# Queries put into compact rows ahead of time and picked by a one-hot matmul, with the softmax steps of two supers interleaved on VectorE

### Which function is being tuned?

```python
Q = (x @ Wq.T + bq).reshape(-1, 8, 32)      # K and V likewise
src, tgt = edges[:, 0], edges[:, 1]
scores = einsum('ehd,egd->ehg', Q[src], K[tgt]) / sqrt(32)
attn = softmax(scores, axis=-1)
msg = einsum('ehg,egd->ehd', attn, V[tgt]).reshape(-1, 256) + edge_emb[edge_types]
messages = segment_sum(msg @ Wo.T + bo, src, num_segments=6250)
out = layernorm(x + messages)               # over 128 features
```

### What does the change do?

The q table is gone. In stage 2 GpSimd scatters each projected tile's q rows into `q_rows`, ordered by the rank of their source among the sources that have edges; a scatter waits for the one before it, and the rows are first filled with zeros. The q rows of a super then lie in one window of 128 rows. In stage 3 SyncE loads that window and a row of block positions with two plain DMAs, VectorE builds a one-hot matrix, and TensorE multiplies the two into PSUM, from where q is transposed. GpSimd's gather of q and the load of its indices are gone. In VectorE's body the order of the softmax steps of two supers changes too: the subtraction of the maximum comes before the weights `at`, and both transposes of k come last.

```diff
 # stage 2, GpSimd
+                for t in range(NT):
+                    gp.wait_ge(qkv_copied, t + 1)
+                    if t >= 1:
+                        gp.wait_ge(rows_put, 16 * t)
+                        gp.sem_inc(rows_free, 1)
+                    gp.indirect_dma_start(out=q_rows, out_offset=bass.IndirectOffsetOnAxis(ap=node_put[:, t:t + 1].bitcast(U32), axis=0),
+                                          in_=qkv[:, t % 2, 0:HD], in_offset=None, bounds_check=TROWS - 1,
+                                          oob_is_err=False).then_inc(rows_put, 16)
 # stage 2, ScalarE
-                        act.wait_ge(qkv_out[par], 32 * (t // 2) if isinstance(t, int) else 16 * (t - par))
+                        act.wait_ge(qkv_out[par], 16 * (t // 2) if isinstance(t, int) else 8 * (t - par))
+                        act.wait_ge(rows_free, t - 1)
 # stage 3, SyncE
+                def load_q(s, k):
+                    if late(s, 2):
+                        sp.wait_ge(q_made, s - 1)
+                        sp.sem_inc(pass_sp, 1)
+                    at = sp.value_load(window_at[0:1, bass.ds(s, 1)], min_val=0, max_val=NT * P)
+                    sp.dma_start(q_win[:, k % 2, :], q_rows[bass.ds(at, P), :]).then_inc(q_in[k % 2], 16)
+                    sp.dma_start(pos_row[:, k % 2, :], head_pos[bass.ds(s * P, P)].unsqueeze(0)
+                                 .to_broadcast([P, P])).then_inc(q_in[k % 2], 16)
 # stage 3, GpSimd
-                    if late(s, 2):
-                        gp.wait_ge(q_turned, s - 1)
-                        gp.sem_inc(pass_pool, 1)
-                    gp.indirect_dma_start(out=qg[:, k % 2, :], out_offset=None, in_=q_tab,
-                                          in_offset=bass.IndirectOffsetOnAxis(ap=blk_src[:, k:k + 1].bitcast(U32), axis=0),
-                                          bounds_check=N - 1, oob_is_err=False).then_inc(q_in[k % 2], 16)
 # stage 3, TensorE, between sum_blocks(s - 3) and values(s - 2)
+                def take_q(i, k, s):
+                    pe.wait_ge(taker_built, s + 1)
+                    pe.wait_ge(q_in[k % 2], uses(i, k, 2, 32))
+                    if late(s, 2):
+                        pe.wait_ge(q_turned, s - 1)
+                    pe.matmul(pq[:, k % 2, 0:HD], taker[:, k % 2, :], q_win[:, k % 2, :], start=True, stop=True).then_inc(q_made, 1)
 # stage 3, VectorE, after the transpose of q
+                    if has(s + 2):
+                        dve.tensor_scalar(taker[:, c % 2, :], pos_row[:, c % 2, :], part_f[:, 0:1], None, ALU.is_equal).then_inc(taker_built, 1)
```

More of the change, by code:

```diff
@@ L82, in sem @@
             return ctx.enter_context(nc.semaphore(name))
-        q_tab = nc.dram_tensor("q_tab", [NT * P, HD], FP32).ap()
         kv_tab = nc.dram_tensor("kv_tab", [NT * P, 2 * HD], FP32).ap()
         slot_dst = nc.dram_tensor("slot_dst", [P * W], I32).ap()
-        head_src = nc.dram_tensor("head_src", [P * W // SLOTS], I32).ap()
+        head_pos = nc.dram_tensor("head_pos", [P * W // SLOTS], FP32).ap()
+        q_rows = nc.dram_tensor("q_rows", [TROWS, HD], FP32).ap()
         sums = nc.dram_tensor("sums", [TROWS, ROW], FP32).ap()
@@ L104, in build @@
         node_row = sb("node_row", [P, NT], I32)
+        node_put = sb("node_put", [P, NT], I32)
         turned_row = sb("turned_row", [P, P])
@@ L120, in build @@
         qd = sb("qd", [P, 2, TPS * BPT, 4 * H])
-        qg = sb("qg", [P, 2, HD])
         c0 = ctx.enter_context(ExitStack())
@@ L146, in build @@
             scan = sb("scan", [P, NT], FP32, c1)
+            put = sb("put", [P, NT], FP32, c1)
+            beyond = sb("beyond", [P, 1], FP32, c1)
             prefix = c1.enter_context(nc.psum_tensor("prefix", [P, 2, 512], FP32))
@@ L263, in _ @@
                 link(dve.tensor_tensor(scan[:, :], scan[:, :], prefix[:, 0, 0:NT], ALU.add))
+                link(dve.tensor_scalar(beyond[:, :], part_f[:, :], float(WINDOW_ROWS), None, ALU.add))
+                link(dve.tensor_scalar(put[:, :], scan[:, :], beyond[:, 0:1], None, ALU.subtract))
+                link(dve.tensor_tensor(put[:, :], put[:, :], busy[:, :], ALU.mult))
+                link(dve.tensor_scalar(node_put[:, :], put[:, :], beyond[:, 0:1], None, ALU.add))
                 link(dve.tensor_scalar(scan[:, :], scan[:, :], float(SPARE_ROW), None, ALU.subtract))
@@ L288, in build @@
             pos = sb("pos", [P, 2, P], FP32, c2)
+            pos_n = sb("pos_n", [P, 2, P], FP32, c2)
             lead = sb("lead", [P, 2], FP32, c2)
@@ L312, in build @@
             qkv_out = [sem("qkv_out0"), sem("qkv_out1")]
+            rows_put, rows_free = sem("rows_put"), sem("rows_free")
             turn_side = (0, 0, 0, 1, 1, 1)
@@ L325, in store_qkv @@
                     sp.sem_inc(pass_sp, 1)
-                    sp.dma_start(q_tab[bass.ds(t * P, P), :], qkv[:, par, 0:HD]).then_inc(qkv_out[par], 16)
                     sp.dma_start(kv_tab[bass.ds(t * P, P), :], qkv[:, par, HD:]).then_inc(qkv_out[par], 16)
@@ L347, in _ @@
                     store_qkv(t, t % 2)
-                sp.wait_ge(qkv_out[0], 32 * (NT // 2 + 1))
-                sp.wait_ge(qkv_out[1], 32 * (NT // 2))
+                sp.wait_ge(qkv_out[0], 16 * (NT // 2 + 1))
+                sp.wait_ge(qkv_out[1], 16 * (NT // 2))
                 sp.wait_ge(decoded, 1)
-                sp.dma_start(head_src.rearrange("(p s) -> p s", p=P), heads[:, :]).then_inc(order_out, 16)
+                sp.dma_start(slot_dst.rearrange("(p s) -> p s", p=P), place[:, :]).then_inc(order_out, 16)
                 sp.wait_ge(decoded, 2)
-                sp.dma_start(slot_dst.rearrange("(p s) -> p s", p=P), place[:, :]).then_inc(order_out, 16)
-                sp.wait_ge(decoded, 3)
                 with nc.allow_non_contiguous_dma(reason="256 elements, once"):
                     sp.dma_start(window_tab.rearrange("(p h) -> p h", h=2), start_i[:, :]).then_inc(starts_out, 16)
+                sp.wait_ge(decoded, 3)
+                sp.dma_start(head_pos.rearrange("(p s) -> p s", p=P), pos_n[:, :, :].rearrange("p h b -> p (h b)")).then_inc(order_out, 16)
                 sp.wait_ge(starts_out, 16)
@@ L364, in _ @@
                 gp.memset(xin[:, :, :].rearrange("p a b -> p (a b)"), 0.0).then_inc(pads_set, 1)
+                gp.wait_ge(inits_out, 48)
+                for t in range(NT):
[6 more added lines that the diff above has]
+                                          oob_is_err=False).then_inc(rows_put, 16)
+                gp.wait_ge(rows_put, 16 * NT)
+                gp.sem_inc(rows_free, 1)
             @block.tensor
@@ L457, in _ @@
                               zero[:, :].unsqueeze(1).to_broadcast([P, nfull, ROW])).then_inc(inits_out, 16)
+                act.dma_start(q_rows[0:nfull * P, :].rearrange("(t p) d -> p t d", p=P),
+                              zero[:, 0:HD].unsqueeze(1).to_broadcast([P, nfull, HD])).then_inc(inits_out, 16)
                 act.dma_start(firsts.rearrange("(t p) d -> p t d", p=P),
@@ L490, in _ @@
                                zero_1[:, 0:1].to_broadcast([P, 2 * TPS * BPT * 4 * H]), ACT.Copy)
-                act.activation(qg[:, :, :].rearrange("p a b -> p (a b)"),
-                               zero_1[:, 0:1].to_broadcast([P, 2 * HD]), ACT.Copy)
                 for n in range(TURNS):
@@ L497, in _ @@
                         act.activation(keys[:, 1 - at, 512 * bank:512 * bank + 512], turn_ps[:, bank, :], ACT.Copy).then_inc(moved, 1)
-                act.wait_ge(inits_out, 32)
+                act.wait_ge(inits_out, 48)
                 act.wait_ge(kinds_counted, 1)
@@ L610, in _ @@
                 done_i = keys[:, side[0], :].bitcast(I32)
-                dve.tensor_scalar(heads[:, :], done_i.rearrange("p (n o) -> p n o", o=SLOTS)[:, :, 0], ROW_SHIFT, DST_MASK,
-                                  ALU.logical_shift_right, ALU.bitwise_and).then_inc(decoded, 1)
+                link(dve.tensor_scalar(heads[:, :], done_i.rearrange("p (n o) -> p n o", o=SLOTS)[:, :, 0], ROW_SHIFT, DST_MASK,
+                                       ALU.logical_shift_right, ALU.bitwise_and))
                 dve.tensor_scalar(place[:, :].rearrange("p (a r j) -> p a r j", r=32, j=TPS),
@@ L615, in _ @@
                                   ALU.bitwise_and).then_inc(decoded, 1)
-                dve.wait_ge(decoded, 1)
                 link(dve.memset(ones_row[:, :], 1.0))
@@ L632, in _ @@
                 for h in range(2):
+                    last = dve.tensor_scalar(pos_n[:, h, :], by_super[:, h, :], start_f[:, h:h + 1], None, ALU.subtract)
+                link(last)
+                dve.sem_inc(decoded, 1)
+                for h in range(2):
                     for half in range(2):
-                        last = dve.tensor_scalar(pos[:, h, :].rearrange("p (i f q b) -> p f i q b", i=BT, f=2, q=4)[:, half],
-                                                 by_super[:, h, :].rearrange("p (q f i b) -> p f i q b", q=4, f=2, i=BT)[:, half],
```

(70 more changed lines are left out.)

### What does the profiler show before the change?

One profiled execution on the slowest core, in us unless ns is written; L12 is line 12 of the kernel. 1 busy time (PEld: TensorE's weight loads), 2 busy tenths in 40 slices (PEclk: granted clock), 3 DMA queues, 4 the chain that ended last, 5 costly groups with the idle time before them and its releaser, 6 DMA issues. The chain is left out here.

```text
span 3773.0 us, 127757 instructions
## 1 busy us (share of the span) xinstructions
PE 2337.1 (62%) x49027; PEld 2006.6 (53%) x49027; DVE 2711.7 (72%) x4077; ACT 1790.2 (47%) x5251; POOL 2284.6 (61%) x2218
## 2 busy tenths in 40 slices
PE   8986011366665666666666666666666676666668
PEld 7943011365555555555555555555555565555546
DVE  8899988576766676677676677667677676777713
ACT  0024000555555565555555555555555555565512
POOL 0000000677777777777777777777777777777723
PEclk9998555677877787877777778778778877888765
DMA  1053000688888888888888888888888888843332
GB/s 35 0 199 118 0 0 13 163 228 226 227 220 220 221 226 218 223 220 226 219 225 219 226 222 222 222 227 227 221 223 227 226 226 218 227 88 59 59 89 78
DMA packets 369650, 653.79 MB, mean 173 GB/s; under 512 B 156138, under 2 KB 220441, under 8 KB 369068
## 3 DMA queue, kind: packets, MB, share of 16 engines
q0 software_dynamic: 167168, 445.45, 44.3%
q1 hardware_dynamic: 195212, 193.76, 18.7%
q10 hardware_dynamic: 6816, 7.38, 0.6%
HBM read 550.48 MB, written 64.85 MB: 163 GB/s over the span
## 5 line engine op out<-in xcount | busy, mean ns | idle before, releaser
L792 POOL DMA_INDIRECT kv<-kv_tab,slot_idx x1912 | 1972.4, 1032 | 607.9 <-issue 553.8
L885 PE MATMUL po<-ad,kv 128*32 128x128 f32 x30592 | 1304.7, 349 | 791.4 <-DMA ad<-at 790.4
L885 PEld LDWEIGHTS po<-ad,kv 128*32 128x32 f32 x30592 | 1237.7, 145 | 896.7 <-issue 891.9
L828 ACT ACTIVATE ex<-sx 32x128 f32<-32x128 f32 x3824 | 1175.1, 307 | 1000.6 <-DVE sx L1004 875.0
L940 DVE STREAM_TRANSPOSE kt<-kv 128x1024 f32<-128x1024 f32 x478 | 589.2, 1233 | 93.4 <-PE ps L869 52.1
L869 PE MATMUL ps<-kt,qd 128*32 128x64 f32 x15296 | 442.0, 231 | 247.8 <-issue 157.9
L784 POOL DMA_INDIRECT qg<-q_tab,blk_src x239 | 252.0, 1054 | 558.4 <-DMA blk_src<-head_src 485.9
L951 DVE STREAM_TRANSPOSE mt<-po 128x256 f32<-128x256 f32 x239 | 106.5, 446 | 590.2 <-PE po L885 557.5
L869 PEld LDWEIGHTS ps<-kt,qd 128*32 128x32 f32 x15296 | 336.5, 114 | 345.1 <-issue 326.7
L813 ACT ACTIVATE qd<-qt 32x256 f32<-32x256 f32 x956 | 395.8, 414 | 108.1 <-DVE qt L933 67.1
L972 DVE TENSOR_REDUCE den<-ex 128x64 f32<-128x512 f32 x239 | 250.4, 1048 | 157.6 <-ACT ex L828 125.5
(11 more groups left out here) (175 smaller groups left out, 1560.8 us busy)
## 6 DMA issues: line engine op xcount, KB each, us to landing
ad<-at SPq DMA_DIRECT2D x1912, 64.0 KB
sums<-summed SPq DMA_DIRECT2D x239, 136.0 KB
kv<-kv_tab,slot_idx POOLq DMA_INDIRECT x1912
kv_tab<-qkv SPq DMA_DIRECT2D x49, 256.0 KB, 2.0
sums<-zero ACTq DMA_DIRECT2D x1, 6936.0 KB, 21.8
q_tab<-qkv SPq DMA_DIRECT2D x49, 128.0 KB, 1.7
qg<-q_tab,blk_src POOLq DMA_INDIRECT x239
firsts<-summed SPq DMA_DIRECT2D x239, 1.1 KB
```

The source lines that it names most:

```text
L792: gp.indirect_dma_start(out=kv[:, r, j, :], out_offset=None, in_=kv_tab, in_offset=bass.IndirectOffsetOnAxis(ap=slot_idx[:, k, j:j + 1].bi ...
L828: last = act.activation(ex[32 * q:32 * q + 32, k % 2, :, :, :].rearrange("p (f i) g h -> p i f g h", i=BT)[:, x], sx[32 * x:32 * x + 32, k ...
L885: last = pe.matmul(po[32 * x:32 * x + 32, k % 2, P * half:P * half + P], kv[:, k % RING, j, HD + g * DH:HD + (g + 1) * DH], ad[:, k % 2, : ...
```

### How fast was the old version?

| what | value |
|---|---|
| time, median of 3 runs | 3772.03 us (3768.39 to 3793.76) |
| time of the profiled execution | 3774.78 us |
| span of the profiled execution | 3773.0 us |
| PE busy | 2337.1 us, 62% |
| VectorE (DVE) busy | 2711.7 us, 72% |
| ScalarE (ACT) busy | 1790.2 us, 47% |
| GpSimd (POOL) busy | 2284.6 us, 61% |
| q0, the DMA queue of the gathers | 445.45 MB, 44.3% of 16 engines' span |
| q1, the DMA queue of SyncE (SP) | 193.76 MB, 18.7% of 16 engines' span |

### What was expected?

GpSimd's gathers were taken to bound stage 3; dropping one of nine would bring 12.0 us a super to 11.0, 1.0 us times 239, about 235 us off, with stage 2 counted as nothing: 3540 us, range 3450 to 3660 us.

### Faster or slower?

Faster: a run takes 1.5% less time than it did.

The changed kernel takes 3721.45 us (3710.49 to 3723.67, 4 runs), the kernel before 3776.4 us beside it. The ratio is 0.9847, with a 95% interval of 0.9822 to 0.9872: faster by about 55 us, where 235 us were forecast.

The account below looks back on a forecast made before the run.

Parts of the forecast that it names:

- GpSimd bounds stage 3 at 11.7 us a super: Stage 3: nine gathers at about 1.03 us plus 0.3 us of issue each take some 11.7 of 12.0 us a super.
- One gather of nine goes, 1.3 us a super: Stage 3, GpSimd: removing one gather saves about 1.3 us a super, 312 us over 239; eight set a 10.5 us floor.
- The loop through the DMAs takes 10.8 us a super: Stage 3: weights, their eight DMAs and values back to VectorE span two supers, about 21.5 us; the change hardly shortens it.
- The loop of the exponentials, from 11.3 to 8.8 us: Stage 3: sum of exponentials to next exponentials; new order removes a k transpose (1.23 us) and the weights (1.29 us).
- The DMA engines would go from 0.8 to 0.9 busy and lengthen the loop: Stage 3: DMA engines' busy share rises from about 0.8 to 0.9, lengthening the weights-to-values loop somewhat.
- The scatters stretch the projection, but the sort ends later: Stage 2: serial scatters stretch the projection by perhaps 100 us, but the sort beside it ends later, so nothing is counted.
- The extra matmul and SyncE's loads could delay the weights by 2 us: Stage 3, strongest counter-case: with loaded DMA engines, weights come 2 us a super later, about 3,850 us; slower by over 1%: 0.08.

### Why was the prediction right or wrong?

The direction was right and the size was not: 55 us came of 235 forecast.

The main cause: in stage 3 the path from the softmax weights through their eight DMAs and the values back to VectorE closes into loops of dependences that already took as long as GpSimd's nine gathers, and the change left their length as it was. With the gather of q left out of the kernel before and nothing put in its place, the time was 3751.6 us, 22 us less: a super still took 12.14 us, and GpSimd waited 326 us for TensorE in place of 52 us. With the loops opened in the changed kernel (one super more of lag, two buffers for the weights, same instructions and bytes) it was 3615.4 us, 106 us less; the second buffer alone gave 50 us of that.

The other part of the gap to the forecast is the end of the hardware loop, which comes every ten supers and was not in the sum. The forecast was 11.0 us a super, and 12.05 us were measured. Away from the ends a super took 11.4 us after the change; the ends added 6.6 us every ten supers, 0.66 us a super. With half as many ends the changed kernel took 3648.7 us, 73 us less.

**GpSimd bounds stage 3 at 11.7 us a super.** Half right. The prediction's own terms, nine times 1.03 and 0.3 us, make 12.0 us and not 11.7, and the eight that remain 10.6 to 10.7 and not 10.5. The nine gathers need 12.0 us by the trace (1.036 us each and 0.30 us of issue), and a super took 12.19 us. That it hardly ever waited (52 us in 2,700) showed it to be nearly full, not that it was alone: VectorE's 536 us of waiting for the values in the same 2,700 us belonged to a second limit at the same height. With the same loops opened in the kernel before, GpSimd never waited longer than its 0.3 us of issue, so there its nine gathers were the limit, and the time fell by 37 us only.

**One gather of nine goes, 1.3 us a super.** Right as a saving of issue time, and the eight left cost 1.038 us each. But the time came back as a wait: GpSimd waited 300.6 us for its buffers after the change, and 52.5 us before.

**The loop through the DMAs takes 10.8 us a super.** This is the step that failed. The 21.5 us for two supers was put together from a few passages of a 40 us stretch of timeline. Averaged over the stage its legs took 24.4 us, 12.2 a super. The legs hold whatever waits the loop has, so that is a bound from above; that the loop was nearly this long is shown by the kernel without the gather of q, where a super took 12.14 us and VectorE's longest wait was the one for the values, 515 us. VectorE's body from mt (the turning back of the product) to the end of the weights, for one, took 6.7 us in the passage read (2016.03 to 2022.75 us) and 7.8 us in the mean; from there to the values it was 9.1 us in that passage and 10.6 us in the mean. After the change the loop took 24.1 us.

Two terms were put at nothing. One is the ends of the hardware loop, which the stretch did not weigh: the two bodies at each end took together 28.4 us before, against 11.7 us for one elsewhere, and 29.4 us after, against 11.4. The other is the single buffer of the weights, which makes the path through the DMAs a loop of one super as well: where VectorE waited for that buffer after the change, 11.4 us passed from one super's weights to the next, already more than the 11.0 us forecast. A floor for the time is only as good as the mean length of the longest loop, and here the 1.4 us a super between 10.8 and 12.2 decided.

**The loop of the exponentials, from 11.3 to 8.8 us.** Right. From the sum of the exponentials to the end of the next ones it took 8.9 us in the median after the change, and 11.3 us before. VectorE's wait for the exponentials, 93.7 us before, was 12.5 us after, and 5.9 us with the new order put alone into the kernel before. That kernel took 3757.2 us, 17 us less, since GpSimd then came up as the limit: VectorE waited 151 us for gathered rows, where it had waited 12 us.

**The DMA engines would go from 0.8 to 0.9 busy and lengthen the loop.** It did not come to that. The share was 0.81 before and after, as a super took nearly as long as before (with the loops opened in the changed kernel, at 11.57 us a super, it was 0.83), and the leg from the last DMA issue to the values took 4.64 and 4.60 us.

**The scatters stretch the projection, but the sort ends later.** Right, and the size, 100 us, was near: the last projecting matmul started at 418.2 us in place of 344.8 us, and TensorE's first transpose for the sort at 512.1 in place of 510.7 us. The first gather of stage 3 came at 676.8 us, and at 676.4 us before.

**The extra matmul and SyncE's loads could delay the weights by 2 us.** They did not: the way from the end of the weights to the issue of their first DMA took 0.30 us, and 0.32 us before, and VectorE's body up to the end of the weights 7.97 us, and 7.82 us before.

### What carries over to other kernels?

An engine that never waits is a limit, but not the only one: where another engine waits for long in the same stage, look for the loops of dependences behind it, one through every buffer that is written again, and take their length as a mean over the stage, loop ends included, before counting what a relief of the first engine brings. Such a mean holds the loop's own waits; leaving the first engine's work out in a trial kernel shows how much of it is length. If the two are close, the gain is capped by the second, and the saved time shows up as a new wait of the relieved engine. Such a loop is opened by one more stage of lag or one more buffer on its path, without any work being saved.

### What did the runs show that was not expected?

The ends of the hardware loop are dear. In the changed kernel the two bodies at each end of the ten-super loop took together 29.4 us, where the others took 11.4 us each: 6.6 us too much at each end. In the kernel before it was 5.0 us. With 20 supers in the loop's body in place of 10, the changed kernel took 3648.7 us in place of 3721.5 us, a larger gain than the change itself. In the changed kernel's trace TensorE stood still for over 2.5 us in the scores, with nothing that it waited for, 28 times between 700 and 3400 us, always in the first of the ten supers of the loop's body, ahead of its first or fifth matmul; one such stop lasted 3.77 us after four matmuls. In each of the 28 stops a packet of 16 KB on q8, which the profile calls the instruction queue, started 2.3 to 3.7 us before TensorE went on, while over the whole stretch such packets came 6.8 us apart in the mean.

The Trainium skill, in "Runtime: NRT & Kernel Launch", section "Instruction fetch mechanics", says that a taken branch to a target outside the instructions already fetched forces a fetch by DMA before execution can go on. The trace agrees with that in the packet of 16 KB within each of the 28 stops; that the stop is a fetch was not shown by a run of its own.

When the loops were opened in the changed kernel by one super more of lag and a second buffer for the weights, the limit moved only a little: from the wait for the product to the wait for the scores (560 us), which TensorE computes behind the values. That this order in TensorE's program is what binds there was argued from the trace and not tried.
